# A gather ring of sixteen pairs in a relational graph network: GpSimd's gather program written out, waiting for products only

## The edit

The ring holds 16 pairs (32 tiles of 256 floats) instead of 8. Its upper part lies in the front of the buffer that held the attention layer's rows, so gring and ht become one buffer and the small arrays behind move back. GpSimd's program is written out for all 208 pairs, with constants for its landing waits; each gather reads its column of the source list directly, without the copies into gidx and their semaphore. The first 16 pairs of a layer are issued without a wait for a slot; later ones wait for the product of the pair that used the slot 16 pairs back, no longer for its sums. The packed word carries a place of 5 bits and a tile number of 9 bits, from which the second place and the landing pair are read. The table of freeing pairs starts at pair 16.

```diff
@@ -56,8 +56,10 @@
 HALVES = -(-RPAIRS // (U // 2))
 JOBC = HALVES * HALF
 HREC = HALF // 2
-WBITS, PBITS, LANDBITS = 7, 4, 8
-PLACE_AT, LAND_AT = 2 * WBITS, 2 * WBITS + 2 * PBITS
+RING = 2 * TU
+WBITS, PBITS, TBITS = 7, RING.bit_length() - 1, 9
+PLACE_AT, TILE_AT = 2 * WBITS, 2 * WBITS + PBITS
+RINGPAIRS = RING // 2
 LASTWIN = NWP - 1
 GT = CT // TU
 GPAIRS = CT // 2
...
@@ -307,8 +312,9 @@
         racc = region[:, 0:2 * NREL * NP].rearrange("p (s n) -> p s n", n=NP)
         assert 2 * NREL * NP <= at and CB * UC * REC <= NWP * VW and NT * D <= NWP * VW
 
-        rootrow = ht_flat[:, 0:D]
-        ln2_at = [D]
+        behind_ring = RING * D - KVRING
+        rootrow = ht_flat[:, behind_ring:behind_ring + D]
+        ln2_at = [behind_ring + D]
 
         def ln2_space(k):
             space = ht_flat[:, ln2_at[0]:ln2_at[0] + NT * k]
...
@@ -318,9 +324,10 @@
         ln2_mv, ln2_sd = ln2_space(2), ln2_space(2)
         hrow = ht_flat[:, ln2_at[0] + 8:ln2_at[0] + 8 + D]
         st_cur, mv_cur = ht_flat[:, ln2_at[0]:ln2_at[0] + 6], ht_flat[:, ln2_at[0] + 6:ln2_at[0] + 8]
-        gring = sb("gring", [P, TU // 2, KVW], F32)
+        assert ln2_at[0] + 8 + D <= 2 * NP
+        gring = rows_ht[:, 0:KVRING].rearrange("p (u k) -> p u k", k=KVW)
         gring_ht = ht_flat[:, 0:TU // 2 * KVW].rearrange("p (u k) -> p u k", k=KVW)
-        gring_r = gring[:, :, :].rearrange("p u k -> p (u k)")[:, 0:TU * D].rearrange("p (u f) -> p u f", f=D)
+        gring_r = rows_ht[:, 0:RING * D].rearrange("p (u f) -> p u f", f=D)
 
         def kv_slot(i):
 
...
@@ -663,48 +670,25 @@
 
             def relation_gathers(l):
 
-                def copy_indices(half, trip):
-                    g.tensor_copy(gidx_r[:, half, :], src_c[:, bass.ds(trip * TU, TU)]).then_inc(s_gi, 1)
-
-                def landed(pair, slot, r):
-                    g.wait_ge(s_g[slot], 32 * (2 * TRIPS + l * GT + r + 1))
+                def landed(i):
+                    g.wait_ge(s_g[i % U], 32 * (2 * TRIPS + l * GT + i // U + 1))
                     g.sem_inc(s_land)
 
-                def step(trip, u, half):
-                    first = isinstance(trip, int) and trip == 0
-                    last = isinstance(trip, int) and trip == GT - 1
-                    if u == 0:
-                        g.wait_ge(s_gi, l * GT + trip + 1)
-                        if not first:
-                            g.reg_load(free_regs, free_t[:, bass.ds(trip * U, U)])
-                    if not (first and u < LAND):
-                        landed(0, (u - LAND) % U, trip if u >= LAND else trip - 1)
-                    if u == U // 2 and not last:
-                        copy_indices(1 - half, trip + 1)
-                    if not first:
-                        freed = g.snap(free_regs[u], min_val=1, max_val=RPAIRS) & FREEMASK
+                for i in range(GPAIRS):
+                    if i % U == 0 and i >= RINGPAIRS:
+                        g.reg_load(free_regs, free_t[:, i:i + U])
+                    if i >= LAND:
+                        landed(i - LAND)
+                    if i >= RINGPAIRS:
+                        freed = g.snap(free_regs[i % U], min_val=1, max_val=RPAIRS) & FREEMASK
                         g.wait_ge(s_prod, freed + l * RPAIRS)
-                        g.wait_ge(s_sp, freed + l * RPAIRS)
                     g.sem_inc(s_gate)
                     for k in range(2):
-                        g.indirect_dma_start(
-                            out=gring_r[:, 2 * u + k, :], out_offset=None, in_=h_d[l],
-                            in_offset=bass.IndirectOffsetOnAxis(ap=gidx_r[:, half, 2 * u + k:2 * u + k + 1], axis=0))\
-                            .then_inc(s_g[u], 16)
-
-                copy_indices(0, 0)
-                for half in range(2):
-                    for u in range(U):
-                        step(half, u, half)
-                with g.Fori(1, GT // 2 - 1) as two:
-                    for half in range(2):
-                        for u in range(U):
-                            step(two * 2 + half, u, half)
-                for half in range(2):
-                    for u in range(U):
-                        step(GT - 2 + half, u, half)
-                for u in range(U - LAND, U):
-                    landed(0, u, GT - 1)
+                        t = 2 * i + k
+                        g.indirect_dma_start(out=gring_r[:, t % RING, :], out_offset=None, in_=h_d[l],
+                                             in_offset=bass.IndirectOffsetOnAxis(ap=src_c[:, t:t + 1], axis=0)).then_inc(s_g[i % U], 16)
+                for i in range(GPAIRS - LAND, GPAIRS):
+                    landed(i)
 
             def divide(l):
 
@@ -808,10 +792,10 @@
                                           skip_runtime_bounds_check_because="the tables hold places of node groups only")
 
             def place(p, k):
-                return field(p, PLACE_AT + k * PBITS, PBITS)
+                return field(p, TILE_AT if k else PLACE_AT, PBITS)
 
             def landed(p):
-                return field(p, LAND_AT, LANDBITS)
+                return field(p, TILE_AT + 1, TBITS - 1) + 1
 
             return load, window, place, landed
 
...
@@ -1787,9 +1771,9 @@
             step(v.tensor_copy(cnt_p, bank[1][0:SEG, 0:NWP]))
             step(v.tensor_copy(winj_f[:, 0:512], bank[4][0:1, 0:512]))
             step(v.tensor_copy(winj_f[:, 512:JOBC], bank[5][0:1, 0:JOBC - 512]))
-            step(v.memset(free_f[:, 0:U], 1.0))
-            step(v.scalar_tensor_tensor(free_f[:, U:GPAIRS], iota_t[0:1, 1:2 * (GPAIRS - U):2], 2.0,
-                                        bank[5][0:1, 128 + U:128 + GPAIRS], ALU.add, ALU.add))
+            step(v.memset(free_f[:, 0:RINGPAIRS], 1.0))
+            step(v.scalar_tensor_tensor(free_f[:, RINGPAIRS:GPAIRS], iota_t[0:1, 1:2 * (GPAIRS - RINGPAIRS):2], 2.0,
+                                        bank[5][0:1, 128 + RINGPAIRS:128 + GPAIRS], ALU.add, ALU.add))
             step(v.tensor_scalar(wt_c[:, :], bank[6][:, 257:256 + 2 * T // P:2], first_c[:, 0:1], float(-W), ALU.add, ALU.mult))
             step(v.tensor_tensor(start_f[:, :], start_f[:, :], bank[6][:, 256:256 + 2 * T // P:2], ALU.subtract))
             step(v.tensor_scalar(tab_win[:, 0:512], bank[2][0:1, 0:512], first_c[0:1, 0:1], None, ALU.add))
@@ -1811,19 +1795,14 @@
             wins = tilej_i.rearrange("o (p k) -> o p k", k=2)
             pairs = tab_tile.rearrange("o (p k) -> o p k", k=2)
             firsts, seconds = winj_i[:, 0:JOBC // 2], winj_i[:, JOBC // 2:JOBC]
-            step(v.tensor_scalar(lands, pairs[:, :, 1], 1, None, ALU.logical_shift_right))
-            step(v.tensor_scalar(firsts, pairs[:, :, 0], TU - 1, PLACE_AT, ALU.bitwise_and, ALU.logical_shift_left))
-            step(v.tensor_scalar(seconds, pairs[:, :, 1], TU - 1, PLACE_AT + PBITS, ALU.bitwise_and, ALU.logical_shift_left))
+            step(v.tensor_scalar(firsts, pairs[:, :, 0], RING - 1, PLACE_AT, ALU.bitwise_and, ALU.logical_shift_left))
+            step(v.tensor_scalar(seconds, pairs[:, :, 1], TILE_AT, None, ALU.logical_shift_left))
             step(v.tensor_scalar(tab_job, wins[:, :, 1], WBITS, None, ALU.logical_shift_left))
             after()
-            step(v.tensor_scalar(lands, lands, 1, None, ALU.add))
             step(v.tensor_tensor(firsts, firsts, seconds, ALU.bitwise_or))
             step(v.tensor_tensor(tab_job, tab_job, wins[:, :, 0], ALU.bitwise_or))
             after()
-            step(v.tensor_scalar(lands, lands, LAND_AT, None, ALU.logical_shift_left))
-            step(v.tensor_tensor(tab_job, tab_job, firsts, ALU.bitwise_or))
-            after()
-            tell("tab", v.tensor_tensor(tab_job, tab_job, lands, ALU.bitwise_or))
+            tell("tab", v.tensor_tensor(tab_job, tab_job, firsts, ALU.bitwise_or))
 
         def edges_of_tiles(v, step, after, tell):
```

More of the change, by code:

```diff
@@ L100 @@
 MASKED, RESTART, KEEP = 1e30, 1e29, -1e30
+assert CT <= 1 << TBITS and TILE_AT + TBITS < 32 and GT % 2 == 0
 assert CT % UC == 0 and CT % TU == 0 and GT % 2 == 0 and CT <= PITCH and N <= PACK and NP * PACK < 1 << 24
@@ L291, in build @@
         nnwt = sb("nnwt", [P, D], F32)
-        ht_flat = sb("ht", [P, 2 * NP], F32)
-        ht = ht_flat[:, :].rearrange("p (c n) -> p c n", c=2)
+        KVRING = TU // 2 * KVW
+        rows_ht = sb("rows_ht", [P, KVRING + 2 * NP], F32)
+        ht_flat = rows_ht[:, KVRING:KVRING + 2 * NP]
+        ht = ht_flat.rearrange("p (c n) -> p c n", c=2)
         REGION = 2 * NP + NWP * P + NWP * VW
@@ L397, in build @@
         pos_hi = sb("pos_hi", [EP, CG], I32)
-        gring_flat = gring[:, :, :].rearrange("p u k -> p (u k)")
+        gring_flat = rows_ht[:, 0:KVRING]
         blank = gring_flat[:, 0:REC]
@@ L416, in build @@
         winj_f, tilej_f, free_f = made(1, JOBC), made(1, JOBC), made(1, GPAIRS)
-        lands, winj_i, tilej_i = made(1, JOBC // 2, I32), winj_f.bitcast(I32), tilej_f.bitcast(I32)
```

(7 more changed lines are left out.)

## The program it belongs to

```python
def _rgcn_layer(x, src, dst, edge_type, edge_attr, W, root, bias, nn_w, nn_b):
    edge_w = edge_attr @ nn_w.T + nn_b              # 53125 x 32 -> 256
    msg = relu(x[src] * edge_w)                     # gather of the source rows
    out = x @ root + bias
    for r in range(3):
        m = where((edge_type == r)[:, None], msg, 0.0)
        s = segment_sum(m, dst, n)
        cnt = segment_sum((edge_type == r), dst, n)
        out = out + (s / maximum(cnt, 1.0)[:, None]) @ W[r]
    return out
...
for l in range(3):
    h = _rgcn_layer(h, src, dst, edge_type, edge_attr, W[l], root[l], bias[l], nn_w, nn_b)
```

## Baseline

| | before |
|---|---|
| median of 3 runs | 3978.79 us (3978.64 to 3980.52) |
| profiled execution: time, span | 3989.55 us, 3987.6 us |
| relational layers, GpSimd's first to last gather | 2167.4 to 3945.1 us |
| busy over the span: PE, DVE, ACT, POOL | 77%, 72%, 39%, 67% |
| granted TensorE clock, mean | 0.907 |

### Its profile

How to read it: one execution, slowest core, us unless ns; L and a number is a source line. 1 busy time by engine, 2 the same in 40 slices (tenths; PEclk the granted TensorE clock), 3 DMA queues, 4 the chain that set the end, 5 groups by cost and what they waited for, 6 DMA issues and landing times.

```text
span 3987.6 us, 117082 instructions
## 1 busy us (share of the span) xinstructions
PE 3060.3 (77%) x28494; PEld 2283.8 (57%) x28494; DVE 2880.6 (72%) x10496; ACT 1569.2 (39%) x4098; POOL 2673.8 (67%) x2838
## 2 busy tenths in 40 slices
PE   5888116777776797777765988897898898988997
PEld 3444014555555475555543777776777776777775
DVE  9999215777775577777756777776777776788887
ACT  1000004777775257777652333332333332322332
POOL 5777755777775267777755667675666665677774
PEclk8777557999998899999986999999999998999998
DMA  3222137888889168888873444443444443444443
GB/s 72 55 56 52 30 107 223 235 237 237 235 237 191 67 190 236 235 236 236 234 167 112 121 120 122 121 123 110 119 124 120 118 122 98 115 117 114 119 117 103
DMA packets 386474, 576.30 MB, mean 145 GB/s; under 512 B 134783, under 2 KB 272434, under 8 KB 386164
## 3 DMA queue, kind: packets, MB, share of 16 engines
q0 software_dynamic: 155264, 442.19, 39.9%
q1 hardware_dynamic: 176106, 123.75, 10.7%
q10 hardware_dynamic: 54794, 6.81, 1.1%
HBM read 531.36 MB, written 41.07 MB: 144 GB/s over the span
## 4 chain that ended last, share of the span: by engine, by line
issue 20%; PE 18%; DMA 14%; POOL 13%; DVE 9%; DVEq 5%; ACT 3%; POOLq 1%; ACTq 1%; SPq 0%
POOL gring L690 7%; PE bank L1308 6%; DMA ht<-kv_rows,gidx 5%; DMA gring<-h_rows,gidx 5%; POOL ht L656 3%; PE bank L1295 3%; DMA gring<-kv_rows,gidx 2%; POOL gring L656 2%; DVE rings L2014 2%; PE bank L1283 2%; PE bank L1204 2%; PE bank L1225 2%; DVE region L2021 1%; PE bank L1237 1%; DVEq L2014 1%
## 5 line engine op out<-in xcount | busy, mean ns | idle before, releaser
L690 POOL DMA_INDIRECT gring<-h_rows,gidx x1248 | 1199.0, 961 | 512.7 <-issue 376.3
L1308 PE MATMUL bank<-rings 128*128 128x96 f32 x6192 | 869.0, 286 | 180.9 <-ACT rings L1391 127.5
L1308 PEld LDWEIGHTS bank<-rings 128*128 128x128 f32 x6192 | 769.9, 194 | 370.5 <-ACT rings L1391 171.6
L1391 ACT ACTIVATE rings<-rings 128x512 f32<-128x512 f32 x774 | 487.5, 630 | 1221.9 <-DVE rings L2014 1176.5
L2014 DVE TENSOR_TENSOR rings<-bank,gring 128x256 f32<-128x256 f32 x1548 | 654.2, 423 | 381.1 <-POOLq L671 236.2
L656 POOL DMA_INDIRECT gring<-kv_rows,gidx x512 | 488.4, 954 | 248.2 <-issue 133.3
L656 POOL DMA_INDIRECT ht<-kv_rows,gidx x512 | 487.8, 953 | 175.5 <-issue 127.8
L2021 DVE TENSOR_TENSOR region<-region,bank 128x192 f32 x1548 | 546.8, 353 | 40.0 <-PE bank L1308 21.5
L1432 ACT ACTIVATE ht<-ht,ntop 128x129 f32<-128x129 f32 x1024 | 413.6, 404 | 299.1 <-DVE ntop L1956 291.1
L631 POOL DMA_INDIRECT edge_records<-rings x416 | 409.8, 985 | 155.1 <-issue 151.7
L1956 DVE CUSTOM_DVE_ANT_0 ht<-bank,rings,ht 128x128 f32<-128x128 f32 x1024 | 357.4, 349 | 207.6 <-PE bank L1237 111.9
(11 more groups left out here) (320 smaller groups left out, 4318.1 us busy)
## 6 DMA issues: line engine op xcount, KB each, us to landing
rings<-node_in_window_T SPq DMA_DIRECT2D x256, 128.0 KB
rings<-edge_attr_T SPq DMA_DIRECT2D x1548, 16.0 KB
gring<-h_rows,gidx POOLq DMA_INDIRECT x1248
kv_rows<-rows SPq DMA_DIRECT2D x50, 258.0 KB, 2.6
ht<-h_rows SPq DMA_DIRECT2D x75, 128.0 KB
gring<-kv_rows,gidx POOLq DMA_INDIRECT x512
ht<-kv_rows,gidx POOLq DMA_INDIRECT x512
region<-edge_records SPq DMA_DIRECT2D x13, 576.0 KB, 6.9
```

The costliest lines, as they stand in the source:

```text
L690: g.indirect_dma_start(out=gring_r[:, 2 * u + k, :], out_offset=None, in_=h_d[l], in_offset=bass.IndirectOffsetOnAxis(ap=gidx_r[:, half, 2 ...
L1308: ins = pe.matmul(b[:, (2 * k + c) * SEG:(2 * k + c + 1) * SEG], prod[:, slot % RL, (2 * k + c) * P:(2 * k + c + 1) * P], one, start=True, ...
L1391: act.activation(prod[:, slot % RL, :], prod[:, slot % RL, :], ACT.Relu).then_inc(s_msg, 1)
```

## Measured

Run time stayed within half a per cent, down by 0.32%.

The changed kernel takes 3965.53 us (median of 16 runs, 3959.29 to 3974.82), beside 3978.71 us for the kernel before (16 runs, 3970.49 to 3985.65). The ratio is 0.9968, 95% interval 0.9961 to 0.9976: 13 us faster, where 75 were forecast, and outside the forecast's range. The profiled executions span 3964.8 us after and 3987.6 us before; 12.1 us of that difference stand ahead of the first relational gather (2155.3 against 2167.4 us), where the change touches only places in the buffers and a few instructions that make the tables, so the traces are compared by their relational layers only. The profiled execution of the kernel before was a long one: 3989.6 us beside a median of 3978.7.

What follows compares the result with a forecast made beforehand. Relation work was taken as nearly balanced between GpSimd and TensorE: GpSimd could recover 77 + 23 + 17 = 117 us, TensorE's limit left 70, absorbed block-matmul bursts made it 75, giving 3904 us (range 3860 to 3950).

Steps and rivals of the forecast that it cites:

- what GpSimd waited for: GpSimd's ring-slot waits in relation work: 77 us for TensorE's sums and 23 us for products recoverable; 20 us for landings stays.
- GpSimd's floor: Relational layers: 416 tiles at 1.26 us cost at least 524 us of GpSimd in a stretch of about 590 us.
- The copies: GpSimd in relation work: removing 78 index copies, 16.6 us busy, counted as 17 us of the 117 us recoverable.
- TensorE's ceiling: Relation work: gain lasts until TensorE limits at 92.7% busy instead of 88 to 90%, about 4% of 1790 us, 70 us.
- The way to the other side: Written-out pairs fetch new instructions on GpSimd: 0.15 us a pair, 94 us, kernel about 4000 us; slower by over 0.2%: 0.07.

## Looking back

### Why the prediction was wrong

The forecast was 3904 us (3860 to 3950), 75 us faster; measured were 3965.5 us, 13 us faster (ratio 0.9968, interval 0.9961 to 0.9976).

**The main cause.** GpSimd paces the relational layers, and it is held by a wait that the change leaves alone: before it issues a pair of gathers it waits for the landing of the pair two back. With that wait moved to four pairs back in the changed kernel, and nothing else, the kernel took 3849.7 us, 0.9694 of the kernel before, some 110 us less than the changed kernel. The gaps between pairs, which held 122 us above their plain 0.30 us in the changed kernel, were then never over 0.33 us, and a layer's gathers took 529 to 531 us in place of 570 to 574. Twelve gaps inside pairs, 19.5 us in all, went too; the program has no wait there, and what they were stays open.

**The step that failed: what GpSimd waited for.** The prediction took from the list of waits that GpSimd lost 77 us to the sums on TensorE and 23 us to products, and that both would be recovered by the longer ring and the dropped wait; it gave the landing wait 20 us. GpSimd waits for landing, product and sums in instructions that follow each other at once, and the profile puts the whole gap down to one of them. In the kernel before the gaps between pairs hold 136 us above 0.30 us each; by the times of the semaphore instructions 117 us of them end at the landing's signal, and the wait for the slot adds 11 us. The confirmation is the label itself: with the ring of eight and the wait for the sums put back into the changed kernel, the time put down to the sums (the profile's "PE bank") rose from nothing to 85.6 us and the time put down to nothing ("issue") fell from 416.3 to 333.3 us, while the kernel took 0.9988 of the kernel before, beside 0.9968 and 0.9973 for the changed kernel. The true size of ring and dropped wait is some 6 to 8 us, not 100; these ratios are not from one chip, and the intervals of 0.9988 and 0.9973 overlap.

**What a look at the lag could have told.** The Relu of a pair of jobs starts some 5 to 10 us after the end of the gather at the same share of the layer, in both kernels, and a pair of gathers takes 2.76 us: two to four pairs of the ring are in use. A ring that is never full is not made faster by doubling it. Even with the landing wait four back, the kernel took 3843.2 us with eight pairs and the wait for the sums, and 3849.7 us with sixteen and without it. Only in the third layer of these two does the lag grow, to 25 us with the ring of sixteen, and there the ring of eight has 8 us of gaps.

**Right, but not used: GpSimd's floor.** The prediction worked out 416 x 1.26 = 524 us for a layer's gathers against a stretch of about 590 us, and said that the landing wait stays. With the wait relaxed a layer's gathers came down to 530 us, so the floor was right to 6 us. A layer's gathers took 575 to 581 us in the kernel before. The some 50 us a layer above the floor should have been divided between the waits, and not booked to the two that the change removes.

**The copies.** The 17 us of the 78 index copies were counted as recovered in full. The changed kernel with the 78 copies put back took 0.9993 (0.9982 to 1.0004) of the kernel before, against 0.9968 and 0.9973 for the changed kernel in two sets of runs. That is about 8 to 10 us, and the intervals do not exclude much less. A likely reason, not shown, is that a copy of 0.21 us can run while GpSimd waits for a landing.

**TensorE's ceiling.** The prediction took 92.7% busy as the most that TensorE can reach and made 4%, 70 us, of it. The changed kernel did not come nearer to that limit: over twelve windows of 100 us, four in each layer, TensorE is busy 89.7% on average before and 89.7% after (88.0 to 93.0% after). And the limit was too low for two of the layers: 94 to 96% with the landing wait four pairs back, about 93% in the third layer. TensorE was not what held the kernel.

**The way to the other side.** The forecast's slower case was the cost of new instructions, 94 us at 0.15 us for a pair. With the program written out and ring, sums and copies as before, the kernel took 1.0018 (1.0009 to 1.0028) of the kernel before. So the direction was right and the size is 7 us, 0.011 us for each of 624 pairs. That kernel also had the changed kernel's joined buffer and packed word, and which of these costs the 7 us was not taken apart. The 18 us of ring, sums and copies less these 7 give the 11 us that the changed kernel showed beside it (3945.6 against 3956.7 us).

### What to carry to other kernels

When several waits stand ahead of one instruction, the profile's releaser names only one: look for the wait whose end stands a fixed time before the start (here 1.0 us after the landing signal), before a gain is booked to a wait that a change removes. Before a ring is made longer, measure how many slots lie between filler and user; here it was two to four of eight. An issuing engine that itself waits for its transfers to land needs a distance of more than landing time plus its own start-up: two pairs, 2.8 us, were too few for 1.9 + 1.0 us, and four cost no gap. Three were not run. One trace for each kernel does not settle 10 us: two traces of the same kernel differed by 18 us in the relational layers.

### What was not expected of the hardware

- The landing signal of a gather of 128 rows of 1 KB came 1.9 us (median) after the gather instruction's end, and about 1.0 us passed from that signal to the start of the next gather; a gather that has nothing to wait for starts 0.30 us after the one before it.
- GpSimd's register load of the freeing table (0.57 us each, 72 times) overlaps a running gather: it never showed as a gap in the kernel with the landing wait four back, where the gaps between pairs hold 3 us above 0.30 us each in three layers.
- With the landing wait two back, GpSimd stopped for 1.0 to 2.0 us between the two gathers of a pair at every 50th pair (every 100th gather), twelve times and 17 to 20 us in all in each trace, at the same pairs in the hardware loop and in the written-out program. With the wait four back the stops were gone in one trace and a single one was left in the other. Their cause is open.
- TensorE ran at 94 to 95% busy at a granted clock of 1.00 (its 2.4 GHz level) from 2260 to 2660 us in the kernel with the landing wait four back, in place of 88 to 90% in the changed kernel.
- The kernel before took 3978.7, 3970.2 and 3956.7 us in three sets of runs. Differences of 10 us can be told only from runs on the same chip.
